# The router's gate by tanh, behind the gelus, and table loads placed by activations of one column

### Which function is being tuned?

```python
x = x + attn_a(layernorm(x))            # circulant projections, 16 heads
x = x + ffn(layernorm(x))               # F1
x = x + attn_b(layernorm(x))            # B: dense + top-k sparse attention, layernorms, relu MLP (L1)
x = x + ffn(layernorm(x))               # F2

def ffn(hidden):                        # mixture of depths, S = 512, D = 128, F = 512
    scores = einsum('bsd,d->bs', hidden, w_router)
    top_scores, top_idx = top_k(scores, S // 2)
    weights = sigmoid(top_scores)
    h = gelu(selected @ W1 + b1)        # tanh approximation
    update = weights[:, :, None] * (h @ W2 + b2)
    return hidden with update added at top_idx
```

### What does the change do?

In F1 and F2 the gate's activation becomes a tanh of half the score, after the four gelus in ScalarE's program, and VectorE forms the gate as 0.5 * tanh + 0.5 in one instruction. Three activations of one column, whose result nobody reads, are added: a gelu ahead of the evacuation in attention A's output projection, an exp after F1's tanh, and a gelu after L1's relus. In F1 the ScalarE program now goes from the score row's evacuation straight to the gelus.

```diff
+        spare = sb("spare", [P, 1])
...
                 elif name == "project_out":
+                    if k == "A":
+                        act.activation(spare[:, :], lam[:, :], ACT.Gelu_apprx_tanh)
                     evacuate(ctxT[:, :], f"T_ctx_{k}", f"ctxT_{k}")
                 elif name == "route":
                     if k == "F1":
                         evacuate(srow[:, :], "score_F1", "srow_F1")
-                    tiles = OWN if k == "F2" else T
-                    act.wait_ge(sem(f"scol_{k}"), tiles)
-                    act.activation(gate[:, 0, 0:tiles], scol[:, 0:tiles], ACT.Exp, scale=-1.0
-                                   ).then_inc(sem(f"gate_exp_{k}"), 1)
                 elif name == "hidden":
...
                         act.activation(hT[:, f, 0:width], wide[f][:, 0:width], func, bias=bias[:, f:f + 1]
                                        ).then_inc(sem(f"act_{k}"), 1)
+                    if k == "L1":
+                        act.activation(spare[:, :], lam[:, :], ACT.Gelu_apprx_tanh)
+                        return
+                    tiles = OWN if k == "F2" else T
+                    act.wait_ge(sem(f"scol_{k}"), tiles)
+                    act.activation(gate[:, 0, 0:tiles], scol[:, 0:tiles], ACT.Tanh, scale=0.5
+                                   ).then_inc(sem(f"gate_tanh_{k}"), 1)
+                    if k == "F1":
+                        act.activation(spare[:, :], lam[:, :], ACT.Exp)
...
-                dve.wait_ge(sem(f"gate_exp_{k}"), 1)
-                chosen = gate[:, 0, 0:tiles]
-                steps.did(dve.tensor_scalar(gate[:, 2, 0:tiles], chosen, 1.0, None, ALU.add))
-                steps.wait()
-                steps.did(dve.reciprocal(gate[:, 3, 0:tiles], gate[:, 2, 0:tiles]))
+                dve.wait_ge(sem(f"gate_tanh_{k}"), 1)
+                steps.did(dve.tensor_scalar(gate[:, 3, 0:tiles], gate[:, 0, 0:tiles], 0.5, 0.5, ALU.mult, ALU.add))
                 steps.wait()
                 steps.did(dve.scalar_tensor_tensor(gate[:, 2, 0:tiles], rank[:, 0:tiles], float(ROUTED),
                                                    gate[:, 3, 0:tiles], ALU.is_lt, ALU.mult))
```

### Where does the old version spend its time?

The page is one execution under the profiler, slowest core; times in us unless marked ns, Lnnn a source line. Parts: engine busy times, 40 slices in busy tenths (PEclk is TensorE's granted clock), DMA queues, the critical chain, the costliest instruction groups (busy, mean ns, idle before and its releaser), DMA issues.

```text
span 277.0 us, 4502 instructions; the slowest of 8 cores (274.4 to 277.0 us)
## 1 busy us (share of the span) xinstructions
PE 238.3 (86%) x1732; PEld 141.0 (51%) x1732; DVE 192.8 (70%) x421; ACT 128.2 (46%) x257; POOL 42.1 (15%) x118
## 2 busy tenths in 40 slices
PE   7779999999988999995989976786864799799994
PEld 2338666766644546351555544445432555455653
DVE  5496677677420466489999999999999940352745
ACT  2404566566561060526666957775533226114014
POOL 4100004000000203001333342432200000010130
PEclk9986999999995999997555979997997559999999
DMA  6800000000000000000000000000000000000000
GB/s 138 251 1 2 0 2 1 2 4 0 2 0 0 2 0 0 2 0 1 0 1 2 1 0 2 0 2 0 4 0 0 0 2 1 0 2 0 1 0 21
DMA packets 1638, 3.13 MB, mean 11 GB/s; under 512 B 336, under 2 KB 1232, under 8 KB 1616
## 3 DMA queue, kind: packets, MB, share of 16 engines
q1 hardware_dynamic: 1616, 2.83, 4.0%
HBM read 2.70 MB, written 0.13 MB: 10 GB/s over the span
## 4 chain that ended last, share of the span: by engine, by line
PE 52%; DVE 38%; ACT 3%; issue 3%; POOL 1%; DMA 1%; DVEq 0%
DVE mpad L813 12%; PE low L490 11%; PE sbank L466 9%; DVE W L839 9%; PE pv L524 8%; DVE top L841 8%; PE low L434 3%; PE sbank L434 3%; PE low L639 3%; PE low L441 2%; PE sbank L597 2%; PE low L561 1%; PE pv L510 1%; PE sbank L627 1%; PE low L446 1%
## 5 line engine op out<-in xcount | busy, mean ns | idle before, releaser
L665 ACT ACTIVATE pT<-low 128x512 f32<-128x512 f32 x128 | 70.1, 593 | 59.3 <-PE low L490 58.5
L490 PE MATMUL low<-qp,kx 32*128 32x256 f32 x512 | 95.1, 458 | 0.5 <-ACT pT L665 0.5
L466 PE MATMUL sbank<-kx,qm 32*128 32x512 f32 x256 | 82.2, 741 | 14.5 <-DVE mpad L813 13.5
L813 DVE TENSOR_REDUCE mpad<-sbank 128x2 f32<-128x1024 f32 x64 | 77.4, 1218 | 18.7 <-PE sbank L466 18.5
L490 PEld LDWEIGHTS low<-qp,kx 32*128 32x128 f32 x512 | 63.3, 214 | 9.5 <-ACT pT L665 3.0
L466 PEld LDWEIGHTS sbank<-kx,qm 32*128 32x128 f32 x256 | 24.3, 209 | 37.8 <-DVE mpad L813 23.4
L524 PE MATMUL pv<-pT,vp 128*32 128x256 f32 x512 | 38.0, 423 | 1.2 <-DVE ctxt L790 1.2
L714 ACT ACTIVATE junk<-E,cand 128x512 bf16<-128x512 f32 x31 | 22.3, 721 | 11.7 <-POOL cand L382 6.1
L434 PE MATMUL sbank<-warm 128*128 128x512 bf16 x100 | 25.1, 403 | 1.4 <-POOL warm L346 1.4
L524 PEld LDWEIGHTS pv<-pT,vp 128*32 128x32 f32 x512 | 14.5, 116 | 19.3 <-issue 12.6
L839 DVE MATCH_REPLACE8 W<-top,W 128x512 f32<-128x512 f32 x36 | 24.2, 676 | 0.0
(11 more groups left out here) (188 smaller groups left out, 251.0 us busy)
## 6 DMA issues: line engine op xcount, KB each, us to landing
w_B<-in_B SPq DMA_DIRECT2D x1, 896.0 KB, 10.4
row_pack<-in_rows SPq DMA_DIRECT2D x1, 704.0 KB, 8.1
w_A<-in_A SPq DMA_DIRECT2D x1, 576.0 KB, 9.6
x<-in_x SPq DMA_DIRECT2D x1, 256.0 KB, 2.9
w_first<-in_first SPq DMA_DIRECT2D x1, 206.0 KB, 2.9
out<-x_out SPq DMA_DIRECT2D x2, 64.0 KB, 1.7
colp<-in_colp SPq DMA_DIRECT2D x1, 0.5 KB, 10.7
own_at<-in_own_at SPq DMA_DIRECT2D x1, 1.0 KB, 11.1
```

The source lines that it names most:

```text
L466: last = pe.matmul(sbank[n % 2][:, c, :], qm[g][lines, tokens], kx[K_OF[g]][lines, :], start=True, stop=True)
L490: last = pe.matmul(low[:, item % ST_BANKS, kt % 2 * HALF:(kt % 2 + 1) * HALF], kx[K_OF[g]][lines, kt * P:(kt + 1) * P], qp[u % 2][lines, : ...
L665: act.activation(pT[u % 2][:, j, 2 * a:2 * a + 2, :], low[:, n % ST_BANKS, :].rearrange("p (k q) -> p k q", q=HALF), ACT.Exp, scale=SCALE) ...
L813: dve.tensor_reduce(lines[:, p % 2 * 2:p % 2 * 2 + 2, ONES_AT[g]], sbank[step % 2][:, :, :], AX.X, ALU.max, negate=True).then_inc(sem("max ...
```

### How long did it take before?

| | |
|---|---|
| median of 3 runs | 278.97 us (277.99 to 279.76) |
| the profiled execution, its own time | 278.69 us |
| span of the slowest core in it (all cores 274.4 to 277.0) | 277.0 us |
| granted TensorE clock, mean, that core | 0.889 |
| TensorE busy | 238.3 us, 86% |
| VectorE busy | 192.8 us, 70% |
| ScalarE busy | 128.2 us, 46% |

### What did the forecast say?

Two short feed-forward stages passing work between TensorE, ScalarE and VectorE were to gain, VectorE limiting the last: 0.5 + 0.65 = 1.15 us of 278.97, so 277.8 us, range 276.8 to 278.9 us; within 1% at 0.90.

### Faster or slower?

The kernel now needs 0.59% more time.

| | before | changed |
|---|---|---|
| median of 20 runs | 279.64 us | 282.37 us |
| ratio, with 95% interval | | 1.0059 (1.0032 to 1.0085) |
| profiled execution, its own time / span of the slowest core | 278.69 / 277.0 us | 282.22 / 280.5 us |
| spans of all cores | 274.4 to 277.0 us | 273.1 to 280.5 us |

The change made the kernel slower.

A forecast was written before the change was run, and what follows sets the result against it.

The forecast's parts named there:

- TensorE loses only that wait: about 0.5 us: F1: with the gelus first and their table loaded earlier, TensorE no longer idles 0.56 us for a gelu; about 0.5 us won.
- The tanh would end just when VectorE has its ranks: F1: the tanh after the gelus ends at about 102.8 us, as VectorE gets its ranks, so nothing is given back.
- exp's load would hide: F1: the load of exp's table falls in idle ScalarE time there and so costs nothing.
- In F2 VectorE would bind: F2: TensorE's 1.26 us wait goes, but VectorE idles only 0.70 us before its first output, so about 0.65 us are won.
- The rival of a load between gelu and tanh: Tanh needs another table: a 1.28 us load delays VectorE's last-stage outputs some 0.6 us; time about 279.1 us.
- the attention between them keeps its instructions: Attention between F1 and F2: its instructions stay as they are, so the change acts only in the two feed-forward stages.
- A changed clock: Attention that is merely shifted: a different granted clock there could move the time a microsecond either way.

### Why was the prediction wrong?

The kernel was forecast at 277.8 us, faster by 0.4%; it is slower by 0.6%, ratio 1.0059 (1.0032 to 1.0085).

Main cause: attention B, which the diff does not touch, begins 0.8 us sooner behind the start of F1, so its work meets the changes of TensorE's clock at another place, and in the slowest core the clock stays at half where TensorE bounds B. There B took 144.7 us instead of 138.6. In four other cores it took 140.3 to 140.5 us and in three 138.6 us, where all eight cores of the kernel before took 138.2 to 138.6 us. Summed up for the slowest core: 1.0 us sooner at F1, which is within the scatter of the cores (94.4 to 96.6 us before), 0.8 us won in F1, 6.1 us lost in B, 0.8 us won behind it, 277.0 to 280.5 us. The chip's time is that of its slowest core: the lowest of the eight fell from 274.4 to 273.1 us, near the forecast gain, and the highest rose.

Shown by two runs that move B, one from each kernel. The kernel before with B brought on 0.57 us sooner, by leaving out statistics of its layer norm and three zero products, took 284.02 us, ratio 1.0147 (1.0092 to 1.0201). The changed kernel with its F1 gelus held back by five copies, so that B began when it used to, took 279.15 us, ratio 0.9980 (0.9954 to 1.0005). Over 64 cores of eight profiles, B took at most 138.7 us in each of the 45 where the first long half-clock stretch began up to 16.56 us behind the start of B's evacuation, and 140.3 to 146.2 us in each of the 14 where it began at 16.60 to 17.15 us. In the five at 18.61 us and later it took 138.1 to 138.2 us four times and 141.6 us once.

One run does not fit as a time. The changed kernel with B delayed as much by six more zero products had the fast B in seven of eight cores of its profile, but took 280.99 us, ratio 1.0054 (1.0027 to 1.0080). Its slowest core lost the time ahead of F1, with TensorE at half clock through the first part of attention A; in all ten of its runs the slowest core stood on the same die, and what the nine without a profile lost, and where, is open.

What is not shown is why the clock stays low in B. TensorE was busy 13.14 of 13.7 us there, and no run varied that alone.

Point by point:

- "TensorE loses only that wait: about 0.5 us" in F1. Right in kind, somewhat small: F1's evacuation to B's fell from 15.33 to 14.54 us, 0.79 us. The wait of 0.56 us went, and the second layer now begins 0.16 us ahead of the recorded end of the hidden products.
- The tanh would end just when VectorE has its ranks, and exp's load would hide. Right: in F1 the tanh ends at 101.67 us, the last rank at 101.83 us, and 6.9 us of idle ScalarE time follow the 1.28 us load and the exp behind it.
- In F2 VectorE would bind, so that 0.65 of 1.26 us are won. Right, and about 0.1 us too small: 26.46 to 25.69 us from L1's evacuation to the end. With only the gate by tanh in F2 and the gelu behind L1's relus the kernel took 278.81 us, ratio 0.9971 (0.9946 to 0.9995).
- The rival of a load between gelu and tanh did not come: the tanh follows the last gelu without one. The Trainium skill's page "ScalarE: Activation LUTs", section "Table sets: the hidden batching unit", names tanh as a member of exp's set, and the load at the exp behind F1's tanh shows that the set in use till then was another one that has it too. The same page's section "What ACT_TABLE_LOAD costs" gives 1.28 us for the load and 2.66 us with a drain; the trace of the kernel before agrees with the first and not with the second, with 1.31 us from the end of the exp (100.25 us) to the first gelu (101.56 us).
- The step that failed: "the attention between them keeps its instructions", taken to mean that it keeps its time. A changed clock was named, but as a microsecond either way around an unmoved mean. It was neither: the eight cores' mean for B rose from 138.4 to 140.3 us, B could hardly gain (138.1 us was the shortest of 64) and could lose up to 8 us, and with eight cores one that loses is enough. The profile had the sign of it: a granted clock of 0.889 over the span and of 0.58 in the 20.5 us just ahead of the stretch of B that TensorE bounds.

### What carries over to other kernels?

Where a stage alternates between half and full clock, the time of everything behind an edit is no constant: read the granted clock of each stage on every core, and ask whether TensorE is the bound just behind the last half-clock stretch. A saving of a microsecond ahead of such a stage should be tried with the stage moved alone, a little sooner and a little later, before it is judged by itself. With eight cores, look at the spread of the cores and not only at the median: here the fastest core told of the gain and the slowest of the loss.

### What did the runs show of the hardware?

- The same instructions of B took 138.1 to 146.2 us. A few hundredths of a microsecond in where the clock fell were enough for most of that: 16.56 us behind the evacuation went with 138.7 us, 16.60 us with 144.7 us.
- At half clock TensorE made 78 matmuls in 13.7 us, at full clock 107, in a stretch that it bounds. In the 20.5 us ahead of it, where VectorE was the bound, a mean granted clock of 0.50 in place of 0.58 cost nothing: 84 matmuls in both kernels.
- The fall does not come at a fixed point of the program: in the kernel before, identical code on eight cores met it 15.78 to 16.48 us behind B's evacuation. The Trainium skill's page "TensorE: Matmul & The Clock Gate", section "What's actually happening", calls the clock's activity watch "free-running"; the scatter between the cores agrees.
- A granted clock of 0.81, neither of the two usual levels of 1.2 and 2.4 GHz, was there for some 4 us ahead of B on all four cores of one die in two of the eight profiles and on two cores of it in a third; with three or six more zero products ahead of B it delayed B by 0.7 to 0.8 us, with the usual number and the gelus held by 0.1 to 0.2 us. The same page, in section "Seeing it yourself", describes a third level at 13/16 of full speed that holds for a whole die; the traces agree with the level, and in two of three with the die.
